# Token attention: where the values' projection stands in a step, and the low part of a pair made in one or in two pieces

### Which function is being tuned?

```python
h = shift_token(x)
qkv = h @ wqkv
q, k, v = jnp.split(qkv, 3, axis=-1)
q, k, v = (to_heads(q), to_heads(k), to_heads(v))
q = l2norm(q) * qs
k = l2norm(k) * ksc
q, k = rotary_xpos(q, k)
o = local_attention(q, k, v)          # scores, softmax over a window, values
x = x + o.transpose(0, 2, 1, 3).reshape(b, n, INNER) @ wo
```

### What does the change do?

In every step the values' projection now stands ahead of the scores. The one subtraction of 128 x 512 elements that makes a pair's low part on GpSimd, in the steps with `i % 4 == 1`, becomes two of 128 x 256, one in that step and one in the next, with the signal after the second. The low parts of pairs 0 and 1 are made as before.

```diff
+def low_half(pool, K, n, q, h):
+
+    S, half = K.s, slice(h * SEQ, (h + 1) * SEQ)
+    pool.wait_ge(S.f_hi, PAIRS * n + q + 1)
+    ins = pool.tensor_tensor(K.hlo[:, q % 2, half], K.hs[:, q % 2, half], K.hhi[:, q % 2, half].bitcast(F32), ALU.subtract)
+    if h == 1:
+        ins.then_inc(S.f_lo, 1)
...
-            if 0 <= i <= LATE and i % 4:
+            if 0 <= i + 3 < TILES:
+                values(i + 3, i)
+            if 0 <= i <= LATE:
                 scores(i)
             if LATE < i < TILES - 1:
                 scores(i + 1)
-            if 0 <= i + 3 < TILES:
-                values(i + 3, i)
-            if 0 <= i <= LATE and i % 4 == 0:
-                scores(i)
             if 1 <= i <= TILES:
                 turn_probabilities(i - 1)
...
-            if i % 4 == 1 and 1 <= i and i // 4 + 2 < PAIRS:
-                low_parts(pool, K, n, i // 4 + 2)
+            if i % 4 in (1, 2) and 1 <= i and i // 4 + 2 < PAIRS:
+                low_half(pool, K, n, i // 4 + 2, i % 4 - 1)
             if 0 <= j < TILES:
                 sums(pool, K, n, j)
```

### What does the profiler show before the change?

How to read it: one execution, slowest core, us unless ns; L and a number is a source line. 1 busy time by engine, 2 the same in 40 slices (tenths; PEclk the granted TensorE clock), 3 DMA queues, 4 the chain that set the end, 5 groups by cost and what they waited for, 6 DMA issues and landing times. The chain is left out here.

```text
span 1752.4 us, 43496 instructions
## 1 busy us (share of the span) xinstructions
PE 1676.7 (96%) x15560; PEld 1090.1 (62%) x15560; DVE 1342.6 (77%) x2369; ACT 1305.6 (75%) x4472; POOL 1121.3 (64%) x1012
## 2 busy tenths in 40 slices
PE   8998899999989999999899999899999989999999
PEld 5664677775657777554444444577776557777655
DVE  5556898984778988456789887889885678898654
ACT  5445788887358888745799998788887538888863
POOL 5556999992579999703322221899995378999730
PEclk9999999999999999999899999999999999999999
DMA  3001111103011110201665553111102102110111
GB/s 91 2 2 43 27 31 26 26 20 88 13 37 26 32 26 20 56 15 35 124 102 100 104 94 59 48 26 32 26 20 56 52 12 44 26 32 20 44 31 42
DMA packets 67309, 74.90 MB, mean 43 GB/s; under 512 B 13380, under 2 KB 50968, under 8 KB 65048
## 3 DMA queue, kind: packets, MB, share of 16 engines
q1 hardware_dynamic: 67096, 72.13, 19.3%
HBM read 28.08 MB, written 10.49 MB: 22 GB/s over the span
## 5 line engine op out<-in xcount | busy, mean ns | idle before, releaser
L536 POOL TENSOR_TENSOR rsum<-pa,pb 128x512 f32<-128x512 f32 x256 | 325.6, 1292 | 63.8 <-DVE pa L452 42.3
L908 ACT ACTIVATE ffn_prob<-sc,ffn_nmax 128x128 f32<-128x128 f32 x928 | 326.7, 387 | 4.1 <-DVE ffn_nmax L824 4.1
L993 POOL TENSOR_TENSOR ffn_prob<-ffn_prob,ffn_rden 128x512 f32<-128x512 f32 x256 | 265.2, 1057 | 52.0 <-DVE ffn_rden L839 44.5
L545 POOL TENSOR_TENSOR rsum<-rsum,ffn_rnt 128x512 f32<-128x512 f32 x256 | 261.4, 1042 | 8.0 <-ACT ffn_rnt L930 5.7
L462 DVE TENSOR_TENSOR pb<-proj,tab 128x512 f32<-128x512 f32 x236 | 161.9, 686 | 85.8 <-ACT rn L506 85.4
L908 ACT ACTIVATION_READ_ACCUMULATOR ffn_prob<-sc,ffn_nmax 128x1 f32 x928 | 210.3, 227 | 0.0
L442 PE MATMUL pt<-ident,rsum 128*128 128x128 f32 x960 | 154.2, 284 | 10.4 <-POOL rsum L545 7.7
L442 PEld LDWEIGHTS pt<-ident,rsum 128*128 128x128 f32 x960 | 100.7, 141 | 91.8 <-ACT ffn_ptb L916 70.5
L824 DVE TENSOR_REDUCE ffn_nmax<-sc 128x4 f32<-128x512 f32 x232 | 148.6, 682 | 11.8 <-PE sc L723 8.5
L473 DVE TENSOR_REDUCE ffn_ss<-rn 128x16 f32<-128x1024 f32 x128 | 154.7, 1209 | 0.0
L452 DVE TENSOR_TENSOR pa<-proj,tab 128x512 f32<-128x512 f32 x236 | 150.9, 681 | 0.0
(11 more groups left out here) (322 smaller groups left out, 4348.7 us busy)
## 6 DMA issues: line engine op xcount, KB each, us to landing
ffn_v<-ffn_v SPq DMA_DIRECT2D x128, 128.0 KB, 2.3
column_ks<-qk_parts SPq DMA_DIRECT2D x64, 128.0 KB, 4.0
rn<-Y SPq DMA_DIRECT2D x32, 128.0 KB, 2.3
qk_parts<-column_hi SPq DMA_DIRECT2D x64, 64.0 KB, 1.6
qk_parts<-column_lo SPq DMA_DIRECT2D x64, 64.0 KB, 1.6
column_qs<-qk_parts SPq DMA_DIRECT2D x32, 128.0 KB
column_qs<-qk_parts SPq DMA_DIRECT2D x64, 64.0 KB
rn<-Y SPq DMA_DIRECT2D x32, 127.5 KB, 2.4
```

The lines of the kernel that those rows point to most:

```text
L536: pool.tensor_tensor(K.sm[:, r, w], K.m1[:, r, w], K.m2[:, r, w], ALU.add).then_inc(S.f_sum, 1)
L545: pool.tensor_tensor(heads(K.sm[:, r, w]), heads(K.sm[:, r, w]), K.rnt[:, r, w * HEADS:(w + 1) * HEADS].unsqueeze(2).broadcast_to([P, HEAD ...
L908: ins = act.activation(K.prob[:, r, e, k], score_banks(i)[e][:, tokens(k)], ACT.Exp, bias=K.nmax[:, r, e, k:k + 1], accum_out=K.den[:, r, ...
L993: pool.tensor_tensor(K.prob[:, r, e], K.prob[:, r, e], K.rden[:, r, e].unsqueeze(2).broadcast_to([P, 4, P]), ALU.mult).then_inc(S.f_pn, 1)
```

### How long did it take before?

| what | before |
|---|---|
| median of 3 executions | 1757.11 us (1752.05 to 1757.42) |
| profiled execution: time | 1754.2 us |
| profiled execution: span | 1752.4 us |
| TensorE busy | 1676.7 us, 96% of the span |
| VectorE busy | 1342.6 us, 77% |
| ScalarE busy | 1305.6 us, 75% |
| GpSimd busy | 1121.3 us, 64% |
| mean granted TensorE clock | 0.993 |
| idle of TensorE before turning probabilities (L733) | 6.3 us in 1024 instructions, 5.7 us of it released by GpSimd's normalising (L993) |

### Did it help?

The edit hardly moved the run time (-0.3%).

| | before | after |
|---|---|---|
| median of 20 executions | 1754.44 us (1751.02 to 1759.56) | 1749.96 us (1744.60 to 1753.20) |
| ratio after to before | | 0.997, 95% interval 0.9963 to 0.9978 |
| profiled execution: time | 1754.2 us | 1746.47 us |
| profiled execution: span | 1752.4 us | 1744.4 us |

The change makes the kernel 0.3% faster: by the interval 0.22% to 0.37%, 3.9 to 6.5 us of 1754.4. The forecast was 1748 us, from a kernel before that was taken at 1757.1; the twenty executions put it at 1754.4.

A forecast was written before the change was run, and what follows sets the result against it. TensorE was taken to bound the kernel, so time follows its step length: 5.0 us from the order and 4.8 us from the halves, 9.8 off 1757.1, gave 1747.3, rounded up to 1748 us, between 1742 and 1757 8 times in 10.

The forecast's parts named there:

- The time follows the length of TensorE's steady steps: Steady token attention: TensorE almost without a gap, 96% of the span; neighbouring steps of 7.30, 7.36 and 7.56 us.
- 0.06 us for each step whose values' projection moves ahead of the scores: Token attention: scores between the projections cost 0.06 us; removed in 21 steps of each of four layers, 5.0 us.
- two parts, 5.0 and 4.8 us: Token attention: 5.0 us from 0.06 us in 21 steps, 4.8 us from 0.20 us six times, in each layer.
- Each half of the low part at about 0.64 us: GpSimd: halves of about 0.64 us each, instead of 1.28 us whole, should fit into the idle time of two steps.
- The evidence for the 0.20 us: Step after the low part: late normalising costs TensorE 0.20 us more, in line with the page's 5.7 us of such waits.
- About 0.7 us for steps at the ends of a layer that keep their waits: Ends of a layer: steps there keep their waits, so 1747.3 us was rounded up to 1748.
- The feared wait: Values' projection waits for ScalarE's copy, 0.29 us margin: 0.2 us lost in some 112 steps, 1769 us; slower given 0.10.
- The level of 1748 us: Whole kernel: 9.8 us off 1757.1 gives 1747.3, rounded up to 1748 us.
- Faster by over 0.3%: Whole kernel: chance 0.70, against 0.20 for within 0.3% and 0.10 for slower.

### Why was the prediction right in direction and range, and why it promised too much?

**Main cause.** The kernel gains because GpSimd's subtraction, which takes 1.28 us in one piece, no longer delays the normalising of the probabilities. TensorE is busy almost without a gap in the token attentions, and in one step of four it lost 0.20 us to that normalising. GpSimd idles 0.6 to 0.9 us in a step without a subtraction; a half of 0.73 us nearly fits into that, the whole does not: the normalising began 2.08 us into its step, and begins 1.59 us into it now. With the halves alone, the old order kept, the kernel took 1748.50 us beside 1754.50 before, ratio 0.9972; with both edits the ratio is 0.997. With the order alone, the low part made whole, it took 1760.41 us, ratio 1.0025. On top of the halves the new order saved 4.2 us in the steady steps and lost 3.6 in the first and last steps of the layers.

**The time follows the length of TensorE's steady steps: right.** A token attention runs in steps, numbered from 0 in each layer, one for each of its 32 tiles. After the change every step from 2 to 25, in all four layers, takes 7.30 us; these 96 steps took 710.42 us before and take 700.80 now, 9.62 less. The forecast was 9.8, and that it came so close is partly luck. The halves alone took 5.43 us off these steps instead of 4.8, as the first wait of each layer, in step 2, costs 0.37 us and not 0.20 (7.73 us beside 7.36). The order gives 4.19 us on top of that instead of 5.0, as only 18 of the 21 steps that were counted lie among the 24 steady ones.

**0.06 us for each step whose values' projection moves ahead of the scores: right in size, but only together with the halves.** With the halves alone three steps of four stay at 7.36, with both they are 7.30. With the order alone two of these three fall to 7.30 too, but the one behind the low part grows from 7.56 to 7.63 us, and steps 2 to 25 gain only 1.6 us. The forecast added two parts, 5.0 and 4.8 us, as if each stood by itself. They do not: TensorE's shorter steps leave GpSimd less time.

**Each half of the low part at about 0.64 us: slightly too small.** It takes 0.73 us, so two cost 0.19 us more than one whole. The idle time absorbed it: the steps with a half are 7.30 us like the others.

**The evidence for the 0.20 us: misread in part.** The forecast took 5.7 us of TensorE's idle time, released by normalising, as a sign of these waits. With the halves alone, where the steady wait is gone, the profile still lists 5.1 us of it: all sixteen waits stand in the first and last steps of the layers. Of the 5.7 us only four waits of about 0.15 us, in the four steps 2, go with the low part. The steady wait was hidden in the length of a merged group of eight transposes. The kernel before, in an undisturbed step and in the one behind the low part:

```profile
254.43 1.04 PE L733 MATMUL pt<-ident,ffn_prob 128*128 128x128 f32 x8
...
261.79 1.24 PE L733 MATMUL pt<-ident,ffn_prob 128*128 128x128 f32 x8
```

**About 0.7 us for steps at the ends of a layer that keep their waits: the step that failed.** The ends do not only keep their waits, they get a new one. In a steady step the values' projection stands behind six products for queries and keys, 1.47 us, in which ScalarE finishes the copy that frees the bank. Step 27 of a layer has no such products, as all 32 tiles are projected by then. The values' projection stands at the very front and waits 0.99 us, with ready scores behind it. The gated part, the half of a layer behind the token attention, then begins 0.68 us later in each layer, 2.7 us in all. With the scores put back ahead in steps 27 and 28 that wait disappears and 0.45 us a layer come back, so the new place in these two steps causes that much. The other 0.23 us go with the new order in the steps ahead of them: with the halves and the old order everywhere the gated part begins as early as before, to 0.01 us. Another 0.9 us went in step 1 of two layers, where the product with the values starts later; a wait for the transfer of values stands there in one of the two, and its cause stays open. 9.62 - 2.72 - 0.93 = 5.97 us, within the measured 3.9 to 6.5.

**The feared wait, for the copy that frees the bank of the values' projection, did not come in the steady part.** ScalarE's copy was to be 0.29 us early there. After the change it ends 1.19 us into a step, 0.28 us ahead of the projection at 1.47, and not one steady step waits for it:

```profile
248.74 0.64 ACT L929 COPY ffn_ot<-ob 128x512 f32<-128x512 f32 x1
```

The same wait appeared at the end of the layer, where the margin had never been looked at: four times, 4.0 us in all.

**The level of 1748 us came close partly by luck.** The sum took 9.8 us off 1757.1, the median of three executions. The median of twenty is 1754.4, and 9.8 off that is 1744.6, while 1749.96 was measured. The gain was forecast at 9.8 us, and by the ratio it is 3.9 to 6.5. Faster by over 0.3%, the case that was given 0.70, is at the edge too: the ratio is 0.997 and its interval runs from 0.22% to 0.37%.

### What carries over to other kernels?

When a long operation sits on an engine that is not the bottleneck, ask whether it fits into that engine's idle time of one step; cut it into pieces that do. Before an order is made the same in all steps, look at the first and last steps, where parts of the step are missing: what gave a wait its cover may be what is missing. Gains of two edits that shift the same engines against each other are to be measured one by one, not added.

### What did the runs show of the hardware?

**A fixed cost on GpSimd.** GpSimd's subtraction of 128 x 512 elements takes 1.277 us and of 128 x 256 elements 0.733 us (medians), which leaves about 0.19 us that does not shrink with the size. The Trainium skill (GPSIMD Engine Reference, section 3.1) puts a two-input elementwise operation at about 2.6 cycles of 1.2 GHz for each element; as an estimate that is 1.11 us for 512, and the traces here lie around it, with 1.04 us for the scaling of queries and keys and 1.28 for this subtraction.

**Between projections and scores TensorE loses about 0.1 us.** From one 512-column matmul of a projection to the next it is 0.23 us. Behind the scores the first two are 0.34 apart, and from the last projection to the score masks it is 0.33. To put projections side by side is worth 0.06 us net for each step. The projection of the values behind the scores, in the kernel before:

```profile
253.62 0.50 PE L420 MATMUL ob<-ffn_wv_hi,ffn_hhi 128*128 128x512 f32 x1
253.96 0.40 PE L421 MATMUL ob<-ffn_wv_lo,ffn_hhi 128*128 128x512 f32 x1
```

**Stretches at the lower clock.** Executions of one kernel spread by up to 9 us, and their mean granted clock goes with it: 1744.6 us at 0.995 and 1753.2 at 0.989 for the changed kernel. The windows view (stretch and its length; busy time of TensorE with instructions; granted clock; share and rate of the transfers) of the kernel before, after, and with the order alone, in a stretch ahead of all that the change touches:

```profile
28.00:32.00 4.00, 2.99 (x24) 0.85 0.02 4
32.00:36.00 4.00, 3.70 (x30) 0.72 0.00 0
```

```profile
28.00:32.00 4.00, 3.23 (x26) 1.00 0.01 4
32.00:36.00 4.00, 3.45 (x51) 1.00 0.00 0
```

```profile
28.00:32.00 4.00, 3.23 (x24) 0.78 0.02 4
32.00:36.00 4.00, 4.00 (x18) 0.50 0.00 0
```

A window at 0.50 ran at 1.2 GHz, one at 1.00 at 2.4 GHz. Where the clock fell TensorE had been less than fully busy (2.99 and 3.23 us of 4 in the stretch of the fall), yet the changed kernel, with the same 3.23, kept its clock. That is most of the reason why the two profiled spans differ by 8.0 us where the parts that the change touches account for 6.0: the first layer starts at 157.50 instead of 159.30 us. The profiled execution with the order alone had more of it, in work that the edit does not touch. In step 0 of a layer the order of TensorE's work is the same in both kernels; there the first layer took 7.11 us instead of 5.73, and the third 7.07 instead of 5.74. The same view of that step of the first layer, with the order alone and then in the kernel before:

```profile
187.00:191.00 4.00, 4.00 (x13) 0.57 0.00 0
```

```profile
184.60:188.60 4.00, 3.90 (x50) 1.00 0.00 0
```

So of the 3.8 us by which that span (1756.2 us) is above 1752.4, 1.3 are the token attentions from step 1 on, and the rest goes with such stretches. The mean clock over the executions was 0.9932 for the kernel before (in the executions beside the experiments), 0.9918 after, 0.9928 with the halves alone and 0.9904 with the order alone. In the kernels with the most executions 0.001 of it goes with 1.1 to 1.4 us, which is enough for the other 3 us of the kernel with the order alone; at a clock of 0.995 that kernel took 1752.36 us in its one such execution, and the kernel before 1751.04 to 1754.50 in four. Whether the order brings the lower clock about was not tried. The execution with the old order in steps 27 and 28 shows a like stretch in step 0 of the first layer (7.08 us), and that kernel is as fast as the changed one; so why the means differ stays open.
